# The first weight chunk of a decoder kernel in two transfers, keys and values ahead of query and gate

## The chip, the cores and the metric

The kernel runs on all eight cores of one Trainium2 chip. Each core has a TensorE (PE) for matrix products, a VectorE (DVE), a ScalarE (ACT), a GpSimd (POOL) and a SyncE (SP) that issues most transfers; sixteen DMA engines move data between the chip's memory and the core's own. The engines run side by side, each in its own order, and wait for one another through semaphores. The metric is the device time of the slowest core in microseconds.

## What is computed

A decoder step on `x` of shape (4, 512, 512): two layers of retention and feed-forward, a quantized linear expert, and a gated feed-forward with a router. The head of the program, with which the change deals, is the input norm, the layer norm and the first layer's retention:

```python
def msr(x, Wq, Wk, Wv, Wg, Wo, gg, gb, D):
    q = (x @ Wq).reshape(b, s, HEADS, HEAD)
    k = (x @ Wk).reshape(b, s, HEADS, HEAD)
    v = (x @ Wv).reshape(b, s, HEADS, HEAD)
    scores = jnp.einsum('bnhd,bmhd->bhnm', q, k) * D
    y = jnp.einsum('bhnm,bmhd->bnhd', scores, v).reshape(b, s, H)
    y = group_norm(y, gg, gb)
    return jax.nn.silu(x @ Wg) * y @ Wo
...
for i in range(L):
    xn = layer_norm(x, ln_gamma, ln_beta)
    ret = msr(xn, Wq[i], Wk[i], Wv[i], Wg[i], Wo[i], gn_gamma[i], gn_beta[i], D) + x
    rn = layer_norm(ret, ln_gamma, ln_beta)
    x = gelu(rn @ W1[i] + b1[i]) @ W2[i] + b2[i] + ret
...
x = x + attn(layernorm(x));  x = x + xattn(layernorm(x), ...);  x = x + ffn(layernorm(x), ...)
```

## The kernel before

Two cores share a batch row; each holds all 512 tokens of it, as four tiles of 128 rows in `resid` (X), and gives one half of the result. Products are made in three passes: every fp32 operand is split into a high part (rounded to fp32r) and a low part (the rest), and `split_product` (L199) issues high by high, high by low and low by high (L202 to L204). So each weight needs two steps before TensorE can use it: the high part is a copy, the low part a subtraction.

The layer's heads come in four chunks of two heads. A chunk of input weights (`wa_attn`, 128 x 2048 fp32, 1 MB) holds four roles of 512 columns each in the order q, k, v, g. It lands in `raw_in` (rawA, two buffers), and its parts go to `w_in` (WA). The halves of its columns, 0 to 1023 ("first") and 1024 to 2047 ("rest", `WSPLIT`), have signals of their own: `wa_hi_first`, `wa_lo_first`, `wa_hi_rest`, `wa_lo_rest`. For the first chunk ScalarE makes the high parts and VectorE the low ones (`first_split_in`, L843 and L1157). For the second, GpSimd makes both parts of the first half (`split_in`, L1672, called at L1741), ScalarE the high and VectorE the low part of the rest (L849 and L1094).

The work goes in eight items per layer, `ITEMS` (L32): item 0 is chunk 0 with the first half of the tokens, item 1 chunk 1 with the same half, items 2 and 3 the same chunks with the second half, and so on. `attn_item` is written out on each engine by hand (L465 on TensorE, L897 on ScalarE, L1251 on VectorE, L1686 on GpSimd), and that order alone decides what runs when. On TensorE an item is: keys and values (`kv_rows`, 24 matmuls), queries (`role` 0, 12 matmuls), the values product of the item before, the turned keys, the scores, and the gate (`role` 3). The first tokens' keys times values give a state (`key_state`, L370) that VectorE sums (`sum_state`, L1240) and that is split into high and low (L955 and L1317) for the items of the second half; the values product of an item of the first half waits for that sum too, as both use bank 4.

Ahead of item 0 the first two tiles of x are normed on VectorE (`input_stats`, `input_var`, `input_rows`), turned on TensorE (L807) and scaled by ScalarE (`ln_affine`, L861, into `x_affine`), and VectorE splits them into `x_turned` (`ln_split`, L1148). `input_resid` (L1195) makes the residual from the same rows. The second half of x goes the same way with its rows made at the end of item 0 (L1319), turned in item 1 and first used by item 2; its product's second k pair waits for the second half of `ln_split`. TensorE runs matmuls on constants (`warm_up`, L795) where it has no work in the head.

SP's transfers leave in the order written (L283 to L296) on one queue: the two first tiles of x, chunk 0, the second half of x, six small constants (`masks_loaded`), chunk 1, and so on.

## Time and profile before

| | us |
|---|---|
| median of 3 runs | 525.06 |
| lowest run | 524.17 |
| the profiled execution, device time | 523.64 |
| its span, slowest core | 521.9 |
| TensorE busy in it | 498.3 (95%) |
| VectorE, GpSimd, ScalarE busy | 352.5, 243.3, 207.2 |

The profile is of one execution, on the core that was slowest. Times in its views count from the span's start. A row of the timeline gives the start, the duration, the engine, the line in the kernel's text, the operation, what it writes and reads, and how many equal ones follow each other; in brackets stands the idle time ahead and what ended it. The chain of waits goes back from the last instruction to what released each step. Matmuls overlap, so the time from one start to the next is the step, not the duration. The page shows the granted TensorE clock as a share of its full 2.4 GHz.

### The profile page before, as it was taken

What the parts mean: (1) busy time and instruction counts of PE and PEld (TensorE: products, weight loads), DVE (VectorE), ACT (ScalarE), POOL (GpSimd) and SP (SyncE); (2) the same over time, 40 slices, a digit from 0 to 9 for tenths busy, and PEclk for the clock granted to TensorE, in tenths of its full rate; (3) what the DMA queues carried; (4) which work ended last, traced back from release to release, by engine and by line L of the source; (5) the groups of instructions that cost most, each with busy time, mean ns of one, the idle gap of its engine ahead of it and who ended that gap; (6) DMA issues with size and microseconds to landing.
All of it is one profiled execution on the core that took longest, in us unless ns stands there. A gap on an engine that the chain in (4) does not pass through costs nothing.

```text
span 521.9 us, 8809 instructions; the slowest of 8 cores (520.5 to 521.9 us)
## 1 busy us (share of the span) xinstructions
PE 498.3 (95%) x3511; PEld 439.2 (84%) x3514; DVE 352.5 (68%) x579; ACT 207.2 (40%) x395; POOL 243.3 (47%) x178
## 2 busy tenths in 40 slices
PE   8799999999999999999999999999999888999997
PEld 3688998987999998989999888999986545999986
DVE  5667666767666264677666676577487995699883
ACT  3244555473433133445445645143431641342320
POOL 1522752683453365226725742652563701574751
PEclk9899999999999999999999999999999999999999
DMA  8603202524223002023007384204023000063521
GB/s 232 199 2 102 102 1 70 175 82 153 89 82 100 21 0 82 1 75 101 29 1 242 105 257 150 95 7 157 1 82 121 1 1 1 6 238 121 181 103 40
DMA packets 10344, 47.07 MB, mean 90 GB/s; under 512 B 1728, under 2 KB 2112, under 8 KB 5952
## 3 DMA queue, kind: packets, MB, share of 16 engines
q1 hardware_dynamic: 10016, 46.42, 27.3%
q8 instruction: 28, 0.46, 0.4%
q10 hardware_dynamic: 288, 0.09, 0.1%
q14 instruction: 12, 0.10, 0.1%
HBM read 45.99 MB, written 0.52 MB: 89 GB/s over the span
## 4 chain that ended last, share of the span: by engine, by line
PE 75%; DVE 10%; POOL 5%; issue 4%; ACT 3%; DMA 2%; SPq 0%; POOLq 0%; ACTq 0%; DVEq 0%
PE bank L202 22%; PE bank L204 21%; PE bank L203 21%; PE bank L439 2%; PE bank L396 2%; DMA raw_in<-wa_attn_dram 2%; DVE x_rows L1136 1%; PE bank L423 1%; POOL w_in L1669 1%; POOL y_rstd L1653 1%; POOL rstd L1658 1%; PE bank L383 1%; ACT w_out L859 1%; ACT x_affine L869 1%; DVE x_turned L1092 1%
## 5 line engine op out<-in xcount | busy, mean ns | idle before, releaser
L202 PE MATMUL bank<-x_turned,w_in 128*128 128x256 f32 x528 | 151.7, 287 | 2.3 <-DVE x_turned L1092 1.8
L203 PE MATMUL bank<-x_turned,w_in 128*128 128x256 f32 x528 | 149.4, 283 | 0.0
L204 PE MATMUL bank<-x_turned,w_in 128*128 128x256 f32 x528 | 149.4, 283 | 0.0
L202 PEld LDWEIGHTS bank<-x_turned,w_in 128*128 128x128 f32 x528 | 101.2, 192 | 5.8 <-issue 2.5
L1649 POOL TENSOR_TENSOR ffn_hidden<-hidden,one 128x512 fp32r<-128x512 f32 x41 | 51.4, 1257 | 111.7 <-ACT hidden L977 76.0
L203 PEld LDWEIGHTS bank<-x_turned,w_in 128*128 128x128 f32 x528 | 101.2, 192 | 0.7
L204 PEld LDWEIGHTS bank<-x_turned,w_in 128*128 128x128 f32 x528 | 101.2, 192 | 0.0
L1092 DVE TENSOR_TENSOR ffn_hidden<-hidden,ffn_hidden 128x512 fp32r<-128x512 f32 x41 | 53.8, 1322 | 48.0 <-POOL ffn_hidden L1649 48.0
L202 PE MATMUL bank<-w_out,ffn_hidden 128*128 128x512 f32 x164 | 64.8, 395 | 0.0
L203 PE MATMUL bank<-w_out,ffn_hidden 128*128 128x512 f32 x164 | 64.0, 390 | 0.0
L204 PE MATMUL bank<-w_out,ffn_hidden 128*128 128x512 f32 x164 | 63.9, 390 | 0.0
L1678 POOL TENSOR_TENSOR w_in<-raw_in,w_in 128x1024 fp32r<-128x1024 f32 x24 | 62.2, 2590 | 1.9
L977 ACT ACTIVATE hidden<-bank,params 128x256 f32<-128x256 f32 x64 | 30.2, 474 | 69.4 <-PE bank L204 69.3
L1649 POOL TENSOR_TENSOR w_in<-raw_in,one 128x1024 fp32r<-128x1024 f32 x24 | 46.3, 1930 | 14.3 <-DMA raw_in<-wa_attn_dram 8.9
L1092 DVE TENSOR_TENSOR w_in<-raw_in,w_in 128x1024 fp32r<-128x1024 f32 x24 | 43.8, 1827 | 4.6 <-ACT w_in L853 2.6
L202 PE MATMUL bank<-w_in,x_turned 128*128 128x256 f32 x128 | 38.1, 298 | 4.5 <-DVE x_turned L1092 4.4
L859 ACT ACTIVATE w_out<-raw_out 128x1024 fp32r<-128x1024 f32 (+2 forms) x25 | 30.0, 1199 | 26.5 <-PE bank L204 26.5
L1092 DVE TENSOR_TENSOR w_out<-raw_out,w_out 128x1024 fp32r<-128x1024 f32 (+2 forms) x27 | 36.9, 1366 | 1.5 <-ACT w_out L859 1.4
L204 PE MATMUL bank<-w_in,x_turned 128*128 128x256 f32 x128 | 36.8, 287 | 0.0
L203 PE MATMUL bank<-w_in,x_turned 128*128 128x256 f32 x128 | 36.7, 287 | 0.0
L204 PEld LDWEIGHTS bank<-w_out,ffn_hidden 128*128 128x128 f32 x164 | 30.8, 188 | 6.7
L202 PEld LDWEIGHTS bank<-w_out,ffn_hidden 128*128 128x128 f32 x164 | 30.9, 188 | 6.1 <-issue 0.4
(234 smaller groups left out, 910.4 us busy)
## 6 DMA issues: line engine op xcount, KB each, us to landing
raw_in<-wa_mlp_dram SPq DMA_DIRECT2D x9, 1024.0 KB, 7.3
raw_in<-wa_attn_dram SPq DMA_DIRECT2D x8, 1024.0 KB, 6.8
raw_in<-wa_ffn_dram SPq DMA_DIRECT2D x8, 1024.0 KB, 9.5
raw_out<-wb_ffn_dram SPq DMA_DIRECT2D x8, 1024.0 KB, 6.5
raw_out<-wb_mlp_dram SPq DMA_DIRECT2D x9, 512.0 KB, 4.9
raw_out<-wb_attn_dram SPq DMA_DIRECT2D x8, 256.0 KB, 3.3
quant_area_attn<-quant_w_dram SPq DMA_DIRECT2D x1, 1024.0 KB, 7.0
quant_area_attn<-x_rows_dram SPq DMA_DIRECT2D x1, 1024.0 KB, 13.2
```

Of the source, the lines that this page charges most:

```text
L202: pe.matmul(out_, wh, vh, start=start, stop=False)
L203: pe.matmul(out_, wh, vl, start=False, stop=False)
L204: return pe.matmul(out_, wl, vh, start=False, stop=stop)
L383: mm = pe.matmul(bank[4][:, 0:4 * HEAD], kR[:, part, t, :], v, start=(t, part) == (0, 0), stop=(t, part) == (HT - 1, 1))
L396: mm = pe.matmul(bank[2 + r][:, j * HALF:HALF + j * P], kT[rows, n % 2, kp, keys], qT[rows, n % 2, qp, rest], start=(kp, qp) == (0, 0), st ...
L423: mm = pe.matmul(o[:, rest], vH[:, n % 2, t, r, :, :].rearrange("p s n -> p (s n)"), S_diag[:, r, 0, cols], start=t == 0 and h == 0, stop= ...
L439: mm = pe.matmul(bank[5][:, at_:at_ + HEAD], yT[:, r, t * P:(t + 1) * P], centre[:, :], start=True, stop=True)
L859: act.activation(WB[:, g % 2, 0, 0:n], rawB[:, g % 2, 0:n], ACT.Copy).then_inc(s["wb_hi"], 1)
L977: act.activation(hid[:, ft, :], bank[ft][:, 0:HALF], ACT.Gelu_apprx_tanh, bias=b1[:, l * CHUNKS + c, ft:ft + 1]).then_inc(s["f_gelu"], 1)
L1092: return dve.tensor_tensor(dst, full, f(hi), ALU.subtract)
L1649: return pool.tensor_tensor(hi, full, one[:, 0:1].to_broadcast([P, n]), ALU.mult)
L1678: pool.tensor_tensor(WA[:, g % 2, 1, 0:WSPLIT], rawA[:, g % 2, 0:WSPLIT], f(WA[:, g % 2, 0, 0:WSPLIT]), ALU.subtract).then_inc(s["wa_lo_fi ...
```

## The change

The first chunk comes by two transfers: the 1024 columns of k and v (signal `raw_kv`), then the 512 of q and the 512 of g (`raw_in0`). The splits go by the same halves. VectorE's low part of q and g stands behind the norm's split, and `input_resid` behind that. The second half of x is issued behind chunk 1, and its statistics and variance move into item 0. Chunk 1's first half gets its high part from ScalarE, between the key copy and the query copy of item 0, and only its low part from GpSimd. The state of item 0 (product, sum, high and low part) moves into item 1. Eight of the eighteen warming matmuls ahead of item 0 go.

```diff
+FIRST_LEAD = 512
 def out_columns(g):
...
-raw_in0 raw_in1 raw_out0 raw_out1
+raw_kv raw_in0 raw_in1 raw_out0 raw_out1
...
+        def key_value_roles(ap):
+            return ap[:, FIRST_LEAD:FIRST_LEAD + WSPLIT].rearrange("p (r n) -> p r n", r=2)
+        def query_gate_roles(ap):
+            return ap.rearrange("p (r n) -> p r n", r=4)[:, 0:4:3, :]
         def hl(ap, *i):
...
             for t in range(HT):
                 sp.dma_start(X[:, t, :], x_rows[:, t, :]).then_inc(s[f"x_loaded{t}"], 16)
-            load_in(0)
-            sp.dma_start(X[:, HT:TT, :], x_rows[:, HT:TT, :]).then_inc(s["x_loaded2"], 16)
+            sp.dma_start(key_value_roles(rawA[:, 0, :]), key_value_roles(wa_attn[0])).then_inc(s["raw_kv"], 16)
+            sp.dma_start(query_gate_roles(rawA[:, 0, :]), query_gate_roles(wa_attn[0])).then_inc(s["raw_in0"], 16)
             for dst, src in ((dec[:, :, :, :, :].rearrange("p a b c d -> p (a b c d)"), decay),
                              (ident2[:, :], consts[:, P:P + HEAD]), (mask[:, 0:HALF], consts[:, P + HEAD:P + HEAD + HALF]),
                              (mask[:, HALF:SCORED], consts[:, P + HEAD:P + HEAD + P]),
                              (Rraw[:, :, :].rearrange("p k n -> p (k n)"), router), (own[:, :], own_half)):
                 sp.dma_start(dst, src).then_inc(s["masks_loaded"], 16)
             load_in(1)
+            sp.dma_start(X[:, HT:TT, :], x_rows[:, HT:TT, :]).then_inc(s["x_loaded2"], 16)
             load_out(0)
             load_out(1)
             for l in range(LAYERS):
...
             def attn_item(l, i):
-                if h == 0:
+                if n == 0:
+                    pe.wait_ge(s["wa_lo_first"], 1)
+                elif h == 0:
...
+                if n == 0:
+                    pe.wait_ge(s["wa_lo_rest"], 1)
+                if n == 1:
+                    key_state(0)
...
-                    key_state(n)
+                    if n:
+                        key_state(n)
...
-            warm_up(bank[0], 18)
+            warm_up(bank[0], 10)
...
             def first_split_in():
+                act.wait_ge(s["raw_kv"], 16)
+                act.activation(key_value_roles(WA[:, 0, 0, :]), key_value_roles(rawA[:, 0, :]), ACT.Copy).then_inc(s["wa_hi_first"], 1)
+                act.wait_ge(s["consts_loaded"], 16 * CONSTS)
+                ln_affine(0, 0, ATTN_LN_BANKS)
                 act.wait_ge(s["raw_in0"], 16)
-                act.activation(WA[:, 0, 0, 0:WSPLIT], rawA[:, 0, 0:WSPLIT], ACT.Copy).then_inc(s["wa_hi_first"], 1)
-                act.activation(WA[:, 0, 0, WSPLIT:2048], rawA[:, 0, WSPLIT:2048], ACT.Copy).then_inc(s["wa_hi_rest"], 1)
+                act.activation(query_gate_roles(WA[:, 0, 0, :]), query_gate_roles(rawA[:, 0, :]), ACT.Copy).then_inc(s["wa_hi_rest"], 1)
             def split_in(g):
...
+            def state_hi(n):
+                c = ITEMS[n % NI][0]
+                act.wait_ge(s["st_sum"], first_half_index(n) + 1)
+                act.activation(state[:, c % 2, :, 0, :], state_sum[:, :, :], ACT.Copy).then_inc(s["st_hi"], 1)
             def attn_item(l, i):
+                if n == 0:
+                    act.wait_ge(s["raw_in1"], 16)
+                    act.activation(WA[:, 1, 0, 0:WSPLIT], rawA[:, 1, 0:WSPLIT], ACT.Copy).then_inc(s["wa_hi_first"], 1)
...
+                if n == 1:
+                    state_hi(0)
...
-                if h == 0:
-                    act.wait_ge(s["st_sum"], first_half_index(n) + 1)
-                    act.activation(state[:, c % 2, :, 0, :], state_sum[:, :, :], ACT.Copy).then_inc(s["st_hi"], 1)
+                if n and h == 0:
+                    state_hi(n)
...
-            act.wait_ge(s["consts_loaded"], 16 * CONSTS)
-            ln_affine(0, 0, ATTN_LN_BANKS)
...
             def first_split_in():
-                low(WA[:, 0, 1, 0:WSPLIT], rawA[:, 0, 0:WSPLIT], WA[:, 0, 0, 0:WSPLIT]).then_inc(s["wa_lo_first"], 1)
-                split_in(0)
+                low(key_value_roles(WA[:, 0, 1, :]), key_value_roles(rawA[:, 0, :]),
+                    key_value_roles(WA[:, 0, 0, :])).then_inc(s["wa_lo_first"], 1)
+                ln_split(0, 0)
+                dve.wait_ge(s["wa_hi_rest"], 1)
+                low(query_gate_roles(WA[:, 0, 1, :]), query_gate_roles(rawA[:, 0, :]),
+                    query_gate_roles(WA[:, 0, 0, :])).then_inc(s["wa_lo_rest"], 1)
             def input_stats(idx, src, part):
...
+            def state_low(n):
+                c = ITEMS[n % NI][0]
+                dve.wait_ge(s["st_hi"], first_half_index(n) + 1)
+                low(state[:, c % 2, :, 1, :], state_sum[:, :, :], state[:, c % 2, :, 0, :]).then_inc(s["st_low"], 1)
             def attn_item(l, i):
...
+                if n == 1:
+                    sum_state(0)
...
                     norm_stats(resid(0), "ln", 2 * (2 * l + 1) + 1, eps=False)
                 dve.wait_ge(s["q_hi"], n + 1)
                 low(qT[:, n % 2, 1, :], bank[1][:, 0:HALF], qT[:, n % 2, 0, :]).then_inc(s["q_low"], 1)
-                if n == 0:
-                    input_var(HT, range(HT))
                 if i in SPLIT_IN_AT and i < NI - 1 and i:
                     split_in(chunk_of(2 * l, SPLIT_IN_AT[i]))
                 dve.wait_ge(s["k_hi"], n + 1)
                 low(kT[:, n % 2, 1, :], bank[0][:, 0:HALF], kT[:, n % 2, 0, :]).then_inc(s["k_low"], 1)
+                if n == 1:
+                    state_low(0)
+                if n == 0:
+                    dve.wait_ge(s["x_loaded2"], 16)
+                    input_stats(HT, resid(1), range(HT))
                 if i == 0:
                     split_in(chunk_of(2 * l, SPLIT_IN_AT[i]))
                 if n == 0:
+                    input_var(HT, range(HT))
                     dve.tensor_scalar(centre[:, :], ident2[:, :], -1.0 / HEAD, None, ALU.add).then_inc(s["centre_set"], 1)
                 elif i == 0:
                     add_out(l * NI - 1, "f_out", "f_added")
...
-                    if h == 0:
+                    if n and h == 0:
...
-                if h == 0:
-                    dve.wait_ge(s["st_hi"], first_half_index(n) + 1)
-                    low(state[:, c % 2, :, 1, :], state_sum[:, :, :], state[:, c % 2, :, 0, :]).then_inc(s["st_low"], 1)
+                if n and h == 0:
+                    state_low(n)
...
                 input_var(t, (t,))
             for t in range(HT):
                 input_rows(t, X, (t,))
+            first_split_in()
             for t in range(HT):
                 input_resid(t, X, (t,))
-            first_split_in()
-            ln_split(0, 0)
-            dve.wait_ge(s["x_loaded2"], 16)
-            input_stats(HT, resid(1), range(HT))
             for l in range(LAYERS):
                 for i in range(NI):
                     attn_item(l, i)
...
+                if n == 0:
+                    input_pow(HT, range(HT))
...
             for t in range(HT):
                 input_pow(t, (t,))
-            pool.wait_ge(s["ln_low"], KT // 2)
-            split_in(chunk_of(0, SPLIT_IN_AT[0]))
-            input_pow(HT, range(HT))
+            pool.wait_ge(s["wa_hi_first"], 2)
+            pool.tensor_tensor(WA[:, 1, 1, 0:WSPLIT], rawA[:, 1, 0:WSPLIT], f(WA[:, 1, 0, 0:WSPLIT]),
+                               ALU.subtract).then_inc(s["wa_lo_first"], 1)
             for l in range(LAYERS):
                 for i in range(NI):
                     attn_item(l, i)
```

ScalarE's order at the program's start, before: the copies of the raw weights (`w_in<-raw_in`), the four affines and the first copies of item 0.

```order
L846 ACTIVATE w_in<-raw_in 128x1024 [waits raw_in0]
L847 ACTIVATE w_in<-raw_in 128x1024
L869 ACTIVATE x_affine<-bank,params 128x256 [waits ln_turned,consts_loaded]
L869 ACTIVATE x_affine<-bank,params 128x256 [waits ln_turned] x3
L902 ACTIVATE k_rows<-bank 128x256 [waits a_kv]
L908 ACTIVATE attn_work<-bank 128x256 [waits a_q]
```

And now:

```order
L862 ACTIVATE w_in<-raw_in 128x1024 [waits raw_kv]
L888 ACTIVATE x_affine<-bank,params 128x256 [waits ln_turned,consts_loaded]
L888 ACTIVATE x_affine<-bank,params 128x256 [waits ln_turned] x3
L866 ACTIVATE w_in<-raw_in 128x2x512 [waits raw_in0]
L926 ACTIVATE k_rows<-bank 128x256 [waits a_kv]
L929 ACTIVATE w_in<-raw_in 128x1024 [waits raw_in1]
L935 ACTIVATE attn_work<-bank 128x256 [waits a_q]
```

The affines stand ahead of the second copy, which takes two pieces of 512 columns, and a copy that waits for chunk 1 (`raw_in1`) stands between the key copy (`k_rows`) and the query copy.

VectorE's order from the second normed tile on, before:

```order
L1192 TENSOR_SCALAR x_rows<-resid,mean_var,in_both 128x512 [waits in_scale]
L1199 TENSOR_SCALAR resid<-resid,mean_var,in_rstd 128x512 [waits ln_rows] x2
L1092 TENSOR_TENSOR w_in<-raw_in,w_in 128x1024 [waits wa_hi_first]
L1092 TENSOR_TENSOR w_in<-raw_in,w_in 128x1024 [waits wa_hi_rest]
L1153 CAST x_turned<-x_affine 128x2x256 [waits ln_affine]
L1092 TENSOR_TENSOR x_turned<-x_affine,x_turned 128x2x256 [waits ln_high]
L1153 CAST x_turned<-x_affine 128x2x256 [waits ln_affine]
L1092 TENSOR_TENSOR x_turned<-x_affine,x_turned 128x2x256 [waits ln_high]
```

And now:

```order
L1222 TENSOR_SCALAR x_rows<-resid,mean_var,in_both 128x512 [waits in_scale]
L1118 TENSOR_TENSOR w_in<-raw_in,w_in 128x1024 [waits wa_hi_first]
L1179 CAST x_turned<-x_affine 128x2x256 [waits ln_affine]
L1118 TENSOR_TENSOR x_turned<-x_affine,x_turned 128x2x256 [waits ln_high]
L1179 CAST x_turned<-x_affine 128x2x256 [waits ln_affine]
L1118 TENSOR_TENSOR x_turned<-x_affine,x_turned 128x2x256 [waits ln_high]
L1118 TENSOR_TENSOR w_in<-raw_in,w_in 128x2x512 [waits wa_hi_rest]
L1229 TENSOR_SCALAR resid<-resid,mean_var,in_rstd 128x512 [waits ln_rows] x2
```

The two residual operations moved from the front of this stretch to its end, and the second low part of the weights went behind the split of the normed rows.

VectorE from item 0's first mask to item 1's `v_decayed_rows`, before:

```order
L1238 TENSOR_TENSOR bank<-bank,causal 128x384 [waits a_diag]
L1248 TENSOR_REDUCE state_sum<-bank 64x64 [waits a_state]
L1248 TENSOR_REDUCE state_sum<-bank 64x64
L1238 TENSOR_TENSOR masked_scores<-bank,causal 128x384 [waits a_diag]
L1092 TENSOR_TENSOR attn_work<-bank,attn_work 128x384 [waits diag_hi]
L1092 TENSOR_TENSOR attn_work<-state_sum,attn_work 128x2x64 [waits st_hi]
L1189 TENSOR_TENSOR in_both<-in_rstd 128x2 [waits norm_pow]
L1192 TENSOR_SCALAR x_rows<-resid,mean_var,in_both 128x512 [waits in_scale]
L1192 TENSOR_SCALAR x_rows<-resid,mean_var,in_both 128x512
L1199 TENSOR_SCALAR resid<-resid,mean_var,in_rstd 128x512 [waits ln_rows]
L1199 TENSOR_SCALAR resid<-resid,mean_var,in_rstd 128x512
L1261 TENSOR_TENSOR v_decayed_rows<-bank,decays 128x256 [waits v_low,v_hi,k_copied]
```

And now:

```order
L1268 TENSOR_TENSOR bank<-bank,causal 128x384 [waits a_diag]
L1268 TENSOR_TENSOR masked_scores<-bank,causal 128x384 [waits a_diag]
L1118 TENSOR_TENSOR attn_work<-bank,attn_work 128x384 [waits diag_hi]
L1219 TENSOR_TENSOR in_both<-in_rstd 128x2 [waits norm_pow]
L1222 TENSOR_SCALAR x_rows<-resid,mean_var,in_both 128x512 [waits in_scale]
L1222 TENSOR_SCALAR x_rows<-resid,mean_var,in_both 128x512
L1229 TENSOR_SCALAR resid<-resid,mean_var,in_rstd 128x512 [waits ln_rows]
L1229 TENSOR_SCALAR resid<-resid,mean_var,in_rstd 128x512
L1296 TENSOR_TENSOR v_decayed_rows<-bank,decays 128x256 [waits v_low,v_hi,k_copied]
L1278 TENSOR_REDUCE state_sum<-bank 64x64 [waits a_state]
L1278 TENSOR_REDUCE state_sum<-bank 64x64
```

The state sum (`state_sum<-bank`) now stands behind item 1's `v_decayed_rows`, and the state's low part (`attn_work<-state_sum`) has left the stretch.

## Rows read from the trace of the kernel before

**Rows 1.** Page, part 1: the span.

```profile
span 521.9 us, 8809 instructions; the slowest of 8 cores (520.5 to 521.9 us)
```

**Rows 2.** Chain of waits, 0 to 70 us: start, us, engine, tile, line.

```profile
1.65 8.67 DMA raw_in<-wa_attn_dram
...
10.34 1.06 ACT w_in L846
11.43 2.36 DVE w_in L1092 x2
13.79 0.35 DVE x_turned L1153
...
17.12 0.21 PE bank L202
...
20.66 0.12 PE bank L202
...
40.20 0.35 PE bank L202
```

**Rows 3.** Table by stretch: us, busy of PE, PEld, DVE, ACT, POOL; clock, DMA share, GB/s.

```profile
10.00:15.00 5.00, 3.19 (x15) 1.30 (x14) 3.54 (x5) 3.82 (x6) 0.00 (x0) 1.00 1.00 299
15.00:20.00 5.00, 4.88 (x27) 4.71 (x28) 2.33 (x6) 0.28 (x1) 3.16 (x2) 0.67 1.02 244
```

**Rows 4.** Timeline, PE: start, us, line, tiles, count, in brackets idle before.

```profile
8.65 0.66 PE L807 MATMUL bank<-ident,x_rows 128*128 128x128 f32 x4 [0.19 <-DVE x_rows L1192]
...
9.14 4.05 PE L798 MATMUL bank<-warm 128*128 128x512 bf16 x18
...
15.00 0.36 PE L202 MATMUL bank<-w_in,x_turned 128*128 128x256 f32 x1 [1.81 <-DVE x_turned L1092]
...
23.38 0.91 PE L396 MATMUL bank<-attn_work 64*128 64x256 f32 x12 [0.92 <-DVE attn_work L1092]
...
31.20 0.28 PE L423 MATMUL bank<-attn_work 128*128 128x256 f32 x1
```

**Rows 5.** Timeline, ACT.

```profile
12.25 1.91 ACT L869 ACTIVATE x_affine<-bank,params 128x256 f32<-128x256 f32 x4
...
21.42 0.38 ACT L908 ACTIVATE attn_work<-bank 128x256 fp32r<-128x256 f32 x1 [1.32 <-PE bank L204]
...
33.20 0.58 ACT L891 ACTIVATE y_parts<-bank 128x512 f32<-128x512 f32 x1
...
33.95 1.93 ACT L869 ACTIVATE x_affine<-bank,params 128x256 f32<-128x256 f32 x4
```

**Rows 6.** Timeline, DVE and POOL.

```profile
16.76 1.89 POOL L1649 TENSOR_TENSOR w_in<-raw_in,one 128x1024 fp32r<-128x1024 f32 x1 [8.94 <-DMA raw_in<-wa_attn_dram]
18.73 2.38 POOL L1678 TENSOR_TENSOR w_in<-raw_in,w_in 128x1024 fp32r<-128x1024 f32 x1
...
22.82 0.42 DVE L1092 TENSOR_TENSOR attn_work<-bank,attn_work 128x256 fp32r<-128x256 f32 x1
23.66 1.23 DVE L1092 TENSOR_TENSOR w_in<-raw_in,w_in 128x1024 fp32r<-128x1024 f32 x1 [0.42 <-ACT w_in L853]
...
55.68 1.96 DVE L1092 TENSOR_TENSOR w_in<-raw_in,w_in 128x1024 fp32r<-128x1024 f32 x1
```

**Rows 7.** Table by stretch, VectorE alone: us, busy (count), clock, DMA share, GB/s.

```profile
15.83:17.42 1.59, 1.53 (x5) 0.79 1.08 224
22.17:22.82 0.65, 0.58 (x5) 1.00 0.15 63
23.24:32.46 9.22, 7.29 (x15) 1.00 0.02 4
27.05:27.69 0.64, 0.58 (x2) 1.00 0.12 26
29.05:29.98 0.93, 0.93 (x1) 1.00 0.00 0
```

**Rows 8.** DMA view of 2.0 to 6.5 us: packets and bytes moved.

```profile
DMA packets 631, 1.12 MB, mean 249 GB/s; under 512 B 192, under 2 KB 320, under 8 KB 568
```

## The prediction

> **What bounds the kernel now.** I read the page first: the span is 521.9 us [rows 1], and the profiled execution took 523.64 us, so 1.7 us lie around the span. Then the chain of waits, followed from the start [rows 2]. It tells where a change of the head can count. The chain begins with the first weight chunk, which lands at 10.32 (1.65 + 8.67), goes through ScalarE's high part of it (1.06) and both of VectorE's low parts (2.36), then through cast and low part of the normed rows, and reaches the first projection at 15.00. At 40.20, where the second k pair of item 2 starts, the chain comes to TensorE's matmuls and stays on them through the next items. So the head counts up to 40.2, and what is late there is late at the end; what comes earlier there comes earlier at the end, as every later wait hangs on this program's own work.
>
> Two further things stand in the head. TensorE waits 1.81 us before 15.00 for VectorE's x_turned, after eighteen warming matmuls [rows 4], and its granted clock, 1.00 in 10 to 15, has a mean of 0.67 in 15 to 20 [rows 3]: the step from one matmul to the next is 0.21 at 17.12 and 0.12 at 20.66 [rows 2], the levels of 1.2 and 2.4 GHz. And VectorE has 7.29 us of work in the 9.22 us between the end of item 0's key low part and the end of item 1's v_decayed [rows 7].
>
> **The change part by part.**
>
> *When k and v land.* The trace of before has no such transfer. From 2.0 to 6.5 us 1.12 MB moved [rows 8]: the first half of x (0.52 MB), the constants (0.09) and 0.5 MB, about half of chunk 0. So the half's bytes are through at about 6.5; below that it can't land. Above, it can't land after the whole chunk, 10.32. At the rate of that row (249 GB/s) the other half is through at about 8.6, and the whole landed 1.7 us behind that; the half, with half as many bytes on each engine to drift apart, I put at 7.6.
>
> *First projection.* ScalarE's copy then runs 7.6 to 8.7 and VectorE's low part (half of 2.36) 8.7 to 9.9. This no longer bounds: the eight transposes end at 8.65 + 0.66 = 9.31 [rows 4], and ScalarE's four affines (1.91 [rows 5], 0.48 each) start there and not behind both weight copies. Two are done at 10.3; from the cast's start to TensorE's start before took 15.00 - 13.79 = 1.21 [rows 2, 4], so the first matmul is at 11.6 and the second k pair about 1.07 later, at 12.7. A landing up to 8.4 changes nothing, since the low part still ends at 10.7 at most, and each us beyond costs less than one. Gain at the first matmul: 3.4. Ten warming matmuls (4.05 / 18 = 0.225 each) end at about 11.5, where the waiting ends; the eight removed ones cost nothing.
>
> *Clock.* With 0.1 and 0.35 us of idle instead of 1.81, I take 2.4 GHz. Then 18 matmuls by 0.119 end the projection at 14.8. Before, about 17 steps took 0.21 instead of 0.12: 1.55 us. Nearest row for what gaps do: a gap of 0.92 ahead of the scores at 23.38 [rows 4] left the clock at 2.4 GHz (steps of 0.12). The bounds are 0 and 1.55.
>
> *Query and gate columns.* They land at about 10.3, as the whole did; copy behind the affines 11.3 to 12.3, low part behind the norm's split 12.5 to 13.7. The query projection wants them at 14.8, so 1.1 us of cover; a landing later than 11.4 costs one for one. The residual's two operations that moved behind them end at 14.7, ahead of item 0's v_decayed at 15.4. The projection then ends at 16.25, and ScalarE's query copy, at 21.42 before [rows 5], can start at 16.45: gain 4.95 = 3.4 + 1.55.
>
> *Second chunk.* It landed at 16.76, where GpSimd's wait for it ends [rows 6]. The x half (0.52 MB) no longer stands ahead, which at the 299 GB/s of 10 to 15 us [rows 3] is 1.75 us: 15.0; bounds 14.7 (at 249 GB/s) and 16.76. GpSimd's rounding (1.89) goes; ScalarE does it in 1.06 between the key copy (ends 15.35) and the query copy (16.45), so it just fits. Queued behind its wait are all of ScalarE's later copies, query high, v high, key high and so TensorE's scores. GpSimd's subtraction (2.38) then ends at 18.8. The x half itself now has the bytes of the old order's second chunk ahead of and in it, so it lands at about 16.7, before VectorE wants it at 17.8; the six small constants come 1.75 earlier and nothing waits for them. SP issues one transfer more and waits for none of these.
>
> *VectorE up to item 1.* The low part of the key ran at 22.82 [rows 6] behind 0.65 of input variance that now lies later; now 17.45, gain 5.4. In the stretch behind it come 1.53 of statistics and 0.58 of variance, out go 0.58 of state sum and 0.93 of state low part [rows 7]: 7.29 + 0.60 = 7.9. Nothing in it waits if the state's wait is gone, so item 1's v_decayed ends at 25.8 instead of 32.46, and the state sum 0.6 later, 26.4. Between them, VectorE's low part of the second chunk ends at 20.6 and item 1's projection starts at 20.7.
>
> *What is late next.* Item 1's key, value, state and query matmuls end at 25.6; its values product needs the state sum and starts at 26.5 (31.20 before [rows 4], gain 4.7), a new wait of 0.9. It gives little away, as ScalarE had been late there: the product takes 1.0, the copy of y starts at 27.55 instead of 33.20, the key copy follows, and the affines of x's second half start at 28.4 instead of 33.95 [rows 5]. From there to item 2 the order is the old one. Gain at 28.4: 5.5. I take 0.3 off for VectorE beside GpSimd's subtraction, by the nearest rows, 1.96 beside such a subtraction against 1.23 without for the same low part [rows 6]; its bounds are 0 and 0.7.
>
> Sum: 3.4 + 1.55 + 0.45 (variance off the key) + 0.1 (state and order) - 0.3 = 5.2 us, against the profiled 523.64: 518.4. That execution lies 1.4 below the median of 525.06 and 0.5 below the lowest run, 524.17; from the middle of these three, 524.3, the forecast is **519.1 us**.
>
> *A rule against it.* The row shows five transfers (two of x, two of constants, the chunk) moving 1.12 MB in 4.5 us [rows 8]. The Trainium skill, DMA: Bandwidth & Descriptors, "Rules for kernel authors", asks for transfers of 1 MiB and more, and "Anatomy of one DMA" gives each about 2 us of fixed time (measured on another issue path). Were this paid in line, the second chunk would land at 17.0 and the sum be 3.6, an estimate from that page of the Trainium skill. Rival two has this mechanism, with a price from rows.
>
> **Rivals.**
> - *The clock falls all the same.* If k and v land after 9, the idle time ahead of the projection grows over 1 us and 1.55 comes back: gain 3.7, 520.6. For it speaks the row at 15.00 with the clock after it; against it that a gap of 0.92 cost nothing. In the Trainium skill, TensorE: Matmul & The Clock Gate, "HAM oscillation", a wait of TensorE for data is what lowers its clock for the burst behind it; the trace agrees at 15.00 and not at 23.38.
> - *The queue is no faster and the second chunk lands late.* At 16.76, as before, ScalarE's copy ends at 17.8 and the query copy with all behind it is 1.35 late: gain 3.9, 520.4. For it: 1.06 us fit with nothing to spare. Against it: half a megabyte fewer ahead.
> - *The change doesn't do what it says.* If the two parts' packets mix and both land at 10.3, copy to 11.4, low part to 12.6, cast and low part to 13.8, TensorE at 13.9: gain 1.1, little else, the clock falls after 2.4 idle: with 0.5 from the later order 1.6, 522.7. Against it: 0.5 MB of the chunk had moved by 6.5.
> - *Slower.* ScalarE's new wait for the second chunk stands in order ahead of the query copy. Each us of landing beyond 15.4 costs a us; it decides from 15.4 + 5.2 = 20.6 on. With a landing at 22, 525.7. The only row, 16.76 with more bytes ahead, speaks against it.
>
> **How the numbers follow.** Forecast, gain of 4.5 to 6 (518.3 to 519.8): 0.62. Clock falls: 0.15. Second chunk late: 0.12. No early landing: 0.05. Slower than before: 0.02. More than 6 (a landing and a clock as forecast, and no new wait at the values): 0.04. The range from 517.0 to 522.0 holds the first three and most of the last: it reaches down to a gain of 7.3 and up to one of 2.3, where both middle rivals come together. A change of 2%, 10.5 us, about what a measurement of this kernel can tell from none, would be twice the sum, more than the head has to give: faster 0.02, same 0.97, slower 0.01.
>
> **What would show it.** First projection at 11.6 with the second k pair at 12.7; granted clock 1.00 in 10 to 20; the query copy at about 16.5 with ScalarE not waiting for the second chunk; VectorE's key low part at 17.5; a wait of about 0.9 for the state sum ahead of item 1's values; item 2's second k pair at 34.9. Wrong would be: TensorE waiting for the query's low part, steps of 0.21, or ScalarE idle until the second chunk lands.

## The result and the profile after

The changed kernel takes 521.51 us in the median against 525.06. The ratio is 0.9937, with a 95% interval from 0.9925 to 0.9949: a gain of 3.3 us (2.7 to 3.9), two thirds of the 5.2 that were forecast. The medians also count a few slow executions (571 to 575 us), which the ratio leaves out. A second run of the same kernel gave 0.9943 [0.9928, 0.9958]. The profiled execution took 521.52 against 523.64, a gain of 2.1; the profiled execution of the kernel before lay 1.4 under its median.

Span and granted clock on the page after, which answer to [rows 1, 3]:

```profile
span 519.7 us, 8795 instructions; the slowest of 8 cores (517.5 to 519.7 us)
...
PEclk9999999999999999999999999999999999999999
```

The slowest core is now core 2. In the table by stretch of this core (columns as in [rows 3]) the clock stays at 2.4 GHz where it had 0.67:

```profile
10.00:15.00 5.00, 4.77 (x32) 3.52 (x31) 4.71 (x8) 2.30 (x4) 0.00 (x0) 1.00 0.99 285
15.00:20.00 5.00, 2.78 (x21) 2.04 (x19) 1.20 (x4) 2.67 (x7) 1.15 (x1) 1.00 1.02 377
```

The chain of waits, core 2, answers to [rows 2]. It no longer begins with the first chunk but with the second (issued at 6.17), goes through ScalarE's copy of it to the query copy, and then, but for one ScalarE copy at 24.80, stays on VectorE until item 1's values:

```profile
6.17 11.52 DMA raw_in<-wa_attn_dram
17.71 1.06 ACT w_in L929
18.77 0.27 ACT attn_work L935
...
21.59 1.41 DVE w_in L1118
...
25.98 1.64 DVE x_rows L1222 x2
...
28.65 0.33 DVE v_decayed_rows L1296
28.98 0.19 DVE state_sum L1278
...
29.78 0.36 PE bank L432
...
31.68 1.94 ACT x_affine L888 x4
...
37.94 0.36 PE bank L210
```

ScalarE's timeline shows where the time went. The copy of k and v waits until 8.28; that of the second chunk's first half waits 2.03 us, and the query copy behind it is late ([rows 5]: 21.42 before, 16.45 forecast):

```profile
8.28 1.06 ACT L862 ACTIVATE w_in<-raw_in 128x1024 fp32r<-128x1024 f32 x1 [5.13 <-DMA raw_in<-wa_attn_dram]
...
17.71 1.06 ACT L929 ACTIVATE w_in<-raw_in 128x1024 fp32r<-128x1024 f32 x1 [2.03 <-DMA raw_in<-wa_attn_dram]
18.68 0.37 ACT L935 ACTIVATE attn_work<-bank 128x256 fp32r<-128x256 f32 x1
```

On core 3, the fastest, the same copy finds the chunk there, and the span is 517.5 us:

```profile
15.70 1.06 ACT L929 ACTIVATE w_in<-raw_in 128x1024 fp32r<-128x1024 f32 x1
16.76 0.38 ACT L935 ACTIVATE attn_work<-bank 128x256 fp32r<-128x256 f32 x1
```

TensorE's timeline, core 2, against [rows 4]: the first matmul is where it was forecast, the values wait 1.68 instead of 0.9, and item 2's second k pair, the end of the head, is at 37.94.

```profile
11.81 0.36 PE L210 MATMUL bank<-w_in,x_turned 128*128 128x256 f32 x1
...
29.78 0.36 PE L432 MATMUL bank<-attn_work 128*128 128x256 f32 x1 [1.68 <-DVE state_sum L1278]
...
37.94 0.36 PE L210 MATMUL bank<-w_in,x_turned 128*128 128x256 f32 x1 [0.72 <-DVE x_turned L1118]
```

Slowest core against slowest core (core 0 before, core 2 after), us from the span's start:

| place | before | forecast | after | gain forecast | gain |
|---|---|---|---|---|---|
| first matmul | 15.00 | 11.6 | 11.81 | 3.4 | 3.2 |
| query copy | 21.42 | 16.45 | 18.68 | 4.95 | 2.7 |
| key low part | 22.82 | 17.45 | 19.66 | 5.4 | 3.2 |
| affines of x's second half | 33.95 | 28.4 | 31.68 | 5.5 | 2.3 |
| item 2, second k pair | 40.20 | 34.9 | 37.94 | 5.3 | 2.3 |

Of the 3.4 up to the first matmul 3.2 are there. Against the forecast, about 2 us are lost at the second chunk's copy and 1 us in VectorE's stretch behind it. The table sets two different cores side by side: from one profile to the other the spans of cores 0 to 7 fell by 3.3, 1.3, 2.0, 4.1, 2.2, 3.9, 3.0 and 2.5.

### The profile page after: what moved, and what is told of

The parts are those of the page before. It is cut to its first block, busy times and chain, and to the rows that moved or that the text cites. A ratio compares the mean times of both kernels' runs of the same rounds, so it can differ in the third digit from the quotient of the medians.

```text
span 519.7 us, 8795 instructions; the slowest of 8 cores (517.5 to 519.7 us)
## 1 busy us (share of the span) xinstructions
PE 494.7 (95%) x3506; PEld 436.7 (84%) x3506; DVE 352.6 (68%) x579; ACT 208.5 (40%) x396; POOL 241.5 (46%) x177
## 4 chain that ended last, share of the span: by engine, by line
PE 74%; DVE 10%; POOL 4%; issue 4%; ACT 3%; DMA 2%; SPq 1%; POOLq 0%; ACTq 0%; DVEq 0%
PE bank L210 22%; PE bank L211 21%; PE bank L212 21%; DMA raw_in<-wa_attn_dram 2%; PE bank L448 2%; PE bank L405 2%; DVE x_rows L1162 1%; PE bank L432 1%; POOL w_in L1706 1%; POOL y_rstd L1690 1%; POOL rstd L1695 1%; ACT w_out L878 1%; ACT x_affine L888 1%; SPq L299 1%; PE bank L392 1%
## 5 line engine op out<-in xcount | busy, mean ns | idle before, releaser
L1715 POOL TENSOR_TENSOR w_in<-raw_in,w_in 128x1024 fp32r<-128x1024 f32 x23 | 59.8, 2599 | 1.8
L1686 POOL TENSOR_TENSOR w_in<-raw_in,one 128x1024 fp32r<-128x1024 f32 x23 | 44.4, 1931 | 5.4 <-DVE x_turned L1118 5.4
L210 PE MATMUL bank<-w_in,x_turned 128*128 128x256 f32 x128 | 37.7, 294 | 3.0 <-DVE x_turned L1118 2.4
L212 PE MATMUL bank<-w_in,x_turned 128*128 128x256 f32 x128 | 36.2, 282 | 0.0
L211 PE MATMUL bank<-w_in,x_turned 128*128 128x256 f32 x128 | 36.1, 282 | 0.0
```

What stands on the lines that cost most here:

```text
L210: pe.matmul(out_, wh, vh, start=start, stop=False)
L211: pe.matmul(out_, wh, vl, start=False, stop=False)
L212: return pe.matmul(out_, wl, vh, start=False, stop=stop)
L1686: return pool.tensor_tensor(hi, full, one[:, 0:1].to_broadcast([P, n]), ALU.mult)
L1715: pool.tensor_tensor(WA[:, g % 2, 1, 0:WSPLIT], rawA[:, g % 2, 0:WSPLIT], f(WA[:, g % 2, 0, 0:WSPLIT]), ALU.subtract).then_inc(s["wa_lo_fi ...
```

## Experiments

Theory L: after the change the landing of the second chunk holds ScalarE, and ScalarE's order holds the query. Theory S: the moved state, with VectorE's order around it, holds item 1's values. Rival: the split of the first chunk is all of the gain. Each ratio is to the kernel before on the same chip; the mean span is over the eight cores of all executions compared (that of before: 522.2). Half an interval is 0.4 to 0.9 us, so a smaller difference between two of these kernels rests on their traces and mean spans, not on the ratios alone.

| kernel | ratio to before | gain, us | mean span |
|---|---|---|---|
| the change (both runs) | 0.9937 [0.9925, 0.9949], 0.9943 [0.9928, 0.9958] | 3.3, 3.0 | 518.8 |
| 1 copy behind the query | 0.9958 [0.9943, 0.9973] | 2.2 | 519.9 |
| 2 first chunk in one transfer | 0.9955 [0.9940, 0.9970] | 2.4 | 520.0 |
| 3 x's second half first | 0.9965 [0.9952, 0.9978] | 1.8 | 520.1 |
| 4 state back in item 0 | 0.9945 [0.9928, 0.9962] | 2.9 | 518.8 |
| 5 GpSimd rounds again | 0.9946 [0.9935, 0.9958] | 2.8 | 519.5 |
| 6 constants behind | 0.9927 [0.9912, 0.9941] | 3.8 | 518.4 |
| 7 residual behind | 0.9913 [0.9900, 0.9927] | 4.6 | 517.8 |
| 8 both 6 and 7 | 0.9925 [0.9908, 0.9943] | 3.9 | 517.4 |
| 9 as 6, one transfer | 1.0022 [1.0013, 1.0032] | -1.2 | 523.3 |
| 10 the split alone | 1.0008 [0.9999, 1.0016] | -0.4 | 522.2 |
| 11 constants behind but the decays, residual behind | 0.9898 [0.9881, 0.9915] | 5.4 | 517.1 |

**The change again**, as control.

> The changed kernel once more, as the measure for the runs beside it. In its first profile the second chunk landed between 15.7 and 17.7 us on the eight cores, and ScalarE's query copy ran between 16.8 and 18.7. Theory L (the late second chunk holds ScalarE on the slowest core): ratio to before 0.993 to 0.995 again, and the core with the latest query copy has the longest span. If the spread between cores is not what sets the end, spans and query copies are not ordered alike.

521.87 us. The copy of the second chunk starts at 16.2 to 17.9 on the eight cores, and the core with the latest (17.85) has the longest span, 519.7. The other seven lie within 518.6 to 519.1 and are not in the order of their copies: here only the latest landing sets the end.

**1. The copy behind the query.**

```diff
-  (behind the key copy)  if n == 0: wait raw_in1; copy WA[:, 1, 0, 0:WSPLIT]
+  (behind the kR copy)   the same
```

> ScalarE's copy of the second chunk's first half moves from ahead of the query copy to behind item 0's other copies, ahead of the copy of the same chunk's rest. Theory L: the query copy runs at 16.5 on every core, VectorE's key low part at 17.5; the second chunk's low part on VectorE then bounds item 1, which starts near 22 on the slowest core instead of 23.05; 0.8 to 1.5 us faster than the change, ratio near 0.991. Rival S (the state's new wait and VectorE's stretch ahead of it are what the sum lacked, not ScalarE's order): within 0.4 us of the change. A third way: the x half or the second chunk's low part is late in any order, and nothing moves.

A miss: 522.75 us, slower by about 0.9. The query copy did come at 16.6 to 17.3 on all cores. But the copy of the second chunk then starts at 17.8 to 18.5 whether or not the chunk has landed earlier, GpSimd's low part of it begins 1.1 later still, and so runs beside VectorE's low part of the other half. VectorE and GpSimd, core 3:

```profile
20.12 2.50 DVE L1118 TENSOR_TENSOR w_in<-raw_in,w_in 128x1024 fp32r<-128x1024 f32 x1 [0.36 <-DVE mean_var L1200]
...
19.16 2.38 POOL L1780 TENSOR_TENSOR w_in<-raw_in,w_in 128x1024 fp32r<-128x1024 f32 x1 [11.70 <-ACT w_in L947]
```

2.50 here and on three other cores, instead of 1.22 to 1.41, and item 1's projection starts at 22.7 to 23.1 (21.1 to 23.1 in the change). So the query copy is not all that the copy holds: the second chunk itself is on the path to item 1, and its copy belongs as early as its landing allows.

**2. The first chunk in one transfer**, all else as in the change.

```diff
-  dma_start(key_value_roles(rawA[:, 0, :]), ...); dma_start(query_gate_roles(rawA[:, 0, :]), ...)
+  load_in(0)
-  warm_up(bank[0], 10)
+  warm_up(bank[0], 18)
```

> Chunk 0 comes in one transfer again and ScalarE waits for the whole of it; eighteen warming matmuls instead of ten; all else as in the change. The first projection then starts near 13.9 instead of 11.8. Theory L: as ScalarE waits for the second chunk anyway on the slow cores, most of these 2 us are hidden there, and the run is 0.3 to 1.2 us slower than the change. Rival D (the split carries its whole 2 us to the end): 2 to 3.5 us slower, ratio near 0.999.

523.08 us. The mean span is 1.2 above the change's; the first matmul came at 13.7 to 14.2 on seven cores, 2 us later than with the split. So of those 2 us only about half reach the end, as theory L has it. The second chunk landed at 16.6 in the mean of the eight cores, and at 16.4 in the profile of the change on the same chip: here the split's extra transfer shows no delay. ScalarE on core 2: nothing waits for the second chunk.

```profile
17.72 1.05 ACT L928 ACTIVATE w_in<-raw_in 128x1024 fp32r<-128x1024 f32 x1
18.88 0.38 ACT L934 ACTIVATE attn_work<-bank 128x256 fp32r<-128x256 f32 x1
```

**3. x's second half ahead of the second chunk again.**

```diff
+  dma_start(X[:, HT:TT, :], ...)   (behind the first chunk)
   (six constants) load_in(1)
-  dma_start(X[:, HT:TT, :], ...)
```

> Only SP's order of the second half of x is undone: it is issued ahead of the six constants and the second chunk again; all else as in the change. Theory L: the second chunk lands about 1.0 to 1.8 us later, ScalarE waits as much longer, and the run is 0.8 to 1.8 us slower than the change, ratio near 0.996. If the landing does not hang on the bytes ahead: the same time as the change.

523.08 us, the mean span 1.3 above the change's, as theory L expects. The second chunk landed at 18.2 in the mean of the eight cores (16.0 and 16.4 in the two profiles of the change). The copy waits on six cores, until 18.1 to 19.7. A part of the loss is the clock's: 30 of the 40 cores compared have a mean clock under 0.998 (22 of 64 in the change); in the profile it falls on cores 3 to 7, between 20 and 28 us, behind TensorE's wait for the query. Core 6:

```profile
19.66 1.06 ACT L929 ACTIVATE w_in<-raw_in 128x1024 fp32r<-128x1024 f32 x1 [3.33 <-DMA raw_in<-wa_attn_dram]
```

**4. The state back in item 0.**

```diff
-  if n == 1: key_state(0)     (and its sum, high and low part in item 1)
+  key_state(n)                (and these in item 0 again)
```

> One part of the change is undone: the product of keys and values that makes item 0's state, its sum and its two parts stand in item 0 again. In the change's trace item 1's values wait 1.6 to 1.7 us for this sum, which VectorE makes behind the second half's rows (1.62 us) and the update of its residual (1.00). Theory S (the moved state costs part of the gain): the wait goes, item 1's values start up to 1.6 us earlier, and the time is 0.8 to 1.6 us below the change's (521.5 to 521.9). Theory L (the landing of the second chunk holds the start, and VectorE's queue behind it only passes that on): the sum and the parts stand ahead of the second half's rows again, so these come later by about what the wait gives back; the time is within 0.6 us of the change's.

521.93 us: no difference. On core 0 the values' wait is gone, but the state's parts stand ahead of x's second half again, whose rows start at 26.84 (24.89 on the same core of the change), and the affines at 30.62 (30.54). The moved state cost nothing that its old place did not; theory S in this form falls.

```profile
25.72 1.01 DVE L1113 TENSOR_TENSOR attn_work<-state_sum,attn_work 128x128 fp32r<-128x128 f32 x1 [0.33 <-ACT attn_work L916]
26.65 0.15 DVE L1214 TENSOR_TENSOR in_both<-in_rstd 128x2 f32<-128x2 f32 x1
26.84 1.00 DVE L1217 TENSOR_SCALAR x_rows<-resid,mean_var,in_both 128x512 f32<-128x512 f32 x2
```

**5. GpSimd makes both parts of the second chunk's first half.**

```diff
-  act: if n == 0: copy WA[:, 1, 0, 0:WSPLIT]
-  pool: subtract
+  pool: split_in(chunk 1)   (round, then subtract)
```

> One part of the change is undone: GpSimd makes both parts of the second chunk's first half, and ScalarE no longer copies it ahead of the query copy. Theory L (ScalarE stands in the query's way until the second chunk has landed): the query copy starts where its projection ends, at 16.6 to 17.0 instead of 16.8 to 18.8 on the eight cores, and the scores 0.5 to 1.5 us earlier; but GpSimd's low part ends 1.9 + 2.4 to 2.6 us behind the landing at 16.4 to 17.7, so at 20.7 to 22.2, near where it ends in the change (21.2); the time is 0 to 0.6 us below the change's. Rival P (GpSimd's two passes come on the path, and slow VectorE beside them): item 1's projection starts later by 0.5 to 1.5 us and the time is 0.5 to 1.5 us above the change's.

522.34 us, the mean span 0.7 above the change's: between the two theories. The query copy is freed (16.4 to 17.3 on seven cores, as L says), but GpSimd's passes start at the landing and take 4.3, and VectorE's low part beside them 2.6 on three cores, as the rival says.

**6. Five constants behind the second chunk and x's second half**, the decays to ScalarE's queue.

```diff
+  sp: load_in(1); dma_start(X[:, HT:TT, :], ...)
   sp: ident2, two masks, router, own_half
-  sp: load_in(1); dma_start(X[:, HT:TT, :], ...)
-  sp: decays                   (counted with the masks)
+  act: decays                  (counted with the identity and params)
```

> One suspected wait is shortened: five of the six constants that stand ahead of the second chunk in the queue (241 KB) go behind the second chunk and x's second half; the decays (32 KB) go to ScalarE's queue. Theory L: the second chunk lands about 1.0 to 1.5 us earlier (241 KB at the 233 GB/s that the change's trace shows for 2.0 to 6.5 us is 1.0 us, and its issue comes 3.6 us earlier), ScalarE's copy of it waits on no core, the query copy starts at 16.4 to 17.2, x's second half is there 1 us earlier, and the time is 0.8 to 1.6 us below the change's. Theory S (the state's wait in VectorE's queue bounds): the wait of 1.6 us at item 1's values stays as it is and the time is within 0.4 us of the change's.

521.41 us, 0.5 to 0.8 better than the change by the ratios; less than expected. The landing is as expected: 14.8 in the mean of the eight cores, no core waits, and the copy starts at 15.2 to 16.2 (15.7 to 17.7 in the change). But the values still wait 1.6, as theory S had it, and on six cores the transposes of x now wait for the decays, here with the first matmul still at 11.4 to 12.4; experiment 8 shows what that can cost.

**7. The residual's update behind item 1's query low part.**

```diff
   input_rows(HT, resid(1), range(HT))
-  input_resid(HT, resid(1), range(HT))
   (item 1, behind q's low part)
+  if n == 1: input_resid(HT, resid(1), range(HT))
```

> One thing is moved that the change did not touch: VectorE's update of the residual's second half (2 instructions, 1.00 us), which stands ahead of item 1's decayed values and the state's sum, goes behind item 1's query low part, where VectorE then waits 1.85 us. Theory S: the state's sum comes 1.0 us earlier, the wait at item 1's values falls from 1.6 to about 0.6 us, and the time is 0.6 to 1.0 us below the change's. Theory L with all of the rest hidden (the values' wait has slack behind it, the affines of x's second half wait for something else): no change, within 0.3 us.

520.73 us, 1.3 to 1.6 us better than the change by the ratios (4.6 against 3.3 and 3.0) and 1.0 by the mean span. What bounds behind the landing is VectorE's order, and not the state's place in it: the update stood ahead of the sum and nobody waited for it. TensorE, core 3:

```profile
27.77 0.35 PE L432 MATMUL bank<-attn_work 128*128 128x256 f32 x1 [0.60 <-DVE state_sum L1278]
```

**8. Both.**

```diff
   (the edits of 6 and 7 together)
-  SyncE's masks count: 6 transfers, the decays first
+  SyncE's masks count: 5 transfers; ScalarE's count: 3, the decays last
```

> The two moves that helped, together: the constants behind the second chunk and x's second half, and the residual's update behind item 1's query low part. Alone they gave 0.5 to 0.8 us (landing) and 1.0 to 1.2 us (residual) by their ratios to the kernel before. If they lie one behind the other on one chain they add: 519.6 to 520.4 us, no core's copy of the second chunk waits, and the wait at item 1's values is about 0.6. If one hides the other, the time is that of the residual's move alone, 520.5 to 521.

Between 519.8 and 522.3 us, by the ratio no better than 7 alone, by the mean span 0.4 better. Four cores have the first matmul at 13.8 to 14.6 (core 5 below) and spans of 518.4 to 519.0, the others 11.8 to 12.5 and 516.4 to 517.2. The transposes wait for the count of ScalarE's queue, in which the decays now stand.

```profile
10.03 1.09 PE L822 MATMUL bank<-ident,x_rows 128*128 128x128 f32 x8 [3.60 <-DMA decays<-decays_dram]
```

**9. As 6, with the first chunk in one transfer.**

```diff
   (the edit of 6)
-  dma_start(key_value_roles(...)); dma_start(query_gate_roles(...)); warm_up(bank[0], 10)
+  load_in(0); warm_up(bank[0], 18)
```

> What the split of the first chunk is worth where the second chunk is not awaited: the constants stand behind the second chunk, and the first chunk comes in one transfer again with the warm-up back at 18. Theory L (in the change the late second chunk took back a part of what the split gave): the first matmul comes at 13.7 to 14.3 instead of 11.4 to 12.4, the query copy at 18.5 to 19.1 instead of 16.3 to 17.3, and the time is 1.6 to 2.4 us above that of the constants moved with the split kept (521.41), twice the 0.6 to 1.3 us that undoing the split cost in the change. Rival (the split is worth 1 us whatever the landing, and the rest of the gain is the order's): 0.6 to 1.2 us above.

526.3 us, but for its own reason: the decays, issued at 1.66, took 10.5 us to land, the transposes waited until 12.2 on the slowest core, and the first matmul came at 16.5 to 19.2. It doesn't tell what the split is worth where the second chunk is early; that stays open.

```profile
1.66 10.53 DMA decays<-decays_dram
```

**10. The split alone**, on the kernel before.

```diff
-  load_in(0)
+  (two transfers, their copies and low parts, ln_affine between the copies,
+   the first half's residual behind them, warm-up of 10)
```

> One part of the change alone on the kernel before: the two transfers of the first chunk with their own copies and low parts, the residual's first update behind them, and the short warm-up. The second chunk stays behind x's second half, GpSimd makes both its parts, and the variance and the state stay where they were. Theory L: the first matmul comes at 11.4 to 12.5 and the query copy at 16.5 to 17.5, but GpSimd's two passes over the second chunk begin at its landing, 16.8 to 18.1 as before, and end at 21.1 to 22.4, and the low parts of item 0's values and keys and the variance stand behind them; item 1's projection starts at 22.5 to 24; the time is 1.2 to 2.4 us below the kernel before (522.7 to 523.9). Rival A (the split is all of it): 3.0 to 3.6 below. Rival N (nothing is gained while the second chunk lands where it did): within 0.8.

525.59 us: nothing is gained. Theory L's numbers and rival A's miss, rival N's hold. The query copy comes at 17.4 to 18.2 on all cores, up to 3.8 us earlier than before, and TensorE then waits. GpSimd and TensorE, core 5:

```profile
19.33 1.89 POOL L1666 TENSOR_TENSOR w_in<-raw_in,one 128x1024 fp32r<-128x1024 f32 x1 [10.50 <-DMA raw_in<-wa_attn_dram]
21.30 3.20 POOL L1695 TENSOR_TENSOR w_in<-raw_in,w_in 128x1024 fp32r<-128x1024 f32 x1
24.47 1.00 POOL L1680 TENSOR_TENSOR in_rstd<-in_var_eps,minus_half 128x4 f32<-128x4 f32 x1
25.44 0.72 POOL L1710 TENSOR_TENSOR attn_work<-v_decayed_rows,attn_work 128x256 fp32r<-128x256 f32 x1
26.12 0.72 POOL L1716 TENSOR_TENSOR attn_work<-k_rows,attn_work 128x256 fp32r<-128x256 f32 x1
...
26.98 1.20 PE L392 MATMUL bank<-attn_work 128*128 128x256 f32 x4 [5.02 <-POOL attn_work L1716]
```

Second chunk, both its parts, the power for the variance, both low parts, state: one chain in GpSimd's order. From GpSimd's start to the state's sum it takes 8.55 or 8.56 us on four cores and 8.74 to 8.91 on the others, whatever the first chunk does. The kernel before had the same chain: on cores 1, 3, 4, 5 and 7 the two lie 8.57 or 8.58 apart. On core 1:

```profile
17.62 1.89 POOL L1649 TENSOR_TENSOR w_in<-raw_in,one 128x1024 fp32r<-128x1024 f32 x1 [8.11 <-DMA raw_in<-wa_attn_dram]
...
26.20 0.59 DVE L1248 TENSOR_REDUCE state_sum<-bank 64x64 f32<-64x128 f32 x2 [1.07 <-PE bank L383]
```

The other three were later: core 2 by a little (8.83 apart), core 6 (9.48) with a clock of 0.57 in 24 to 28, and core 0, whose rows the prediction read, by its first chunk and its clock (10.3).

One thing stays open here. In this profile SyncE issued the second chunk at 7.1 to 9.1 (6.3 to 7.0 before), and it landed at 17.8 in the mean, on two cores past 19 (17.4 before, at most 17.9). How much of the split's gain went there is not shown.

**11. The constants but the decays behind, the residual behind.** The decays stay in SyncE's queue right behind the first chunk, with a count of their own.

```diff
   (the edit of 7)
   sp: (first chunk) decays           (on a count that is free until the end)
+  sp: load_in(1); dma_start(X[:, HT:TT, :], ...)
   sp: ident2, two masks, router, own_half
-  sp: load_in(1); dma_start(X[:, HT:TT, :], ...)
```

> Both helpful moves again, without the wait that the first try of the constants brought in: there the 32 KB of decays went through ScalarE's queue, landed 6.7 to 10.5 us after their issue, and held TensorE's transposes of x, which wait for that queue's count (first matmul at 13.8 to 14.6 on four cores). Here the decays stay in SyncE's queue, right behind the first chunk and with a count of their own; the other five constants go behind the second chunk and x's second half; the residual's update stays behind item 1's query low part. Theory L (the second chunk's landing is what was late): the first matmul comes at 11.3 to 12.8 on all cores, none waits for the second chunk by more than 0.3 us, the query copy starts at 16.3 to 17.6, item 1's values wait 0.6, and the time is 519.2 to 520.2. If the landing is not on the path once the residual is moved: 520.4 to 521.0, as with that move alone.

519.66 us, 5.4 us under before (4.5 to 6.2): the lowest of all. No core's copy waits for the second chunk, the values wait 0.6, and the eight spans lie within 1 us:

```profile
span 517.8 us, 8795 instructions; the slowest of 8 cores (516.8 to 517.8 us)
...
16.97 1.05 ACT L929 ACTIVATE w_in<-raw_in 128x1024 fp32r<-128x1024 f32 x1
18.13 0.38 ACT L935 ACTIVATE attn_work<-bank 128x256 fp32r<-128x256 f32 x1
```

The first matmul came at 12.1 to 13.2 and the query copy at 17.0 to 18.1, both later than expected by about 0.5, since k and v landed as late as 9.7; the time expected was met all the same. The second chunk landed at 14.4 in the mean. Of the 0.8 us to kernel 7, 0.7 are in the mean span; the two intervals overlap.

## Why the prediction was right or wrong

- **The number.** The stated range held the time because its upper part had been drawn for both middle rivals together; the band that was given 0.62, 518.3 to 519.8, did not hold it. The gain came a good third short, and the steps below say where.
- **k and v land at 7.6, first matmul at 11.6**: 7.0 to 9.3 by core, 8.28 on the slowest, there with the first matmul at 11.81 and the second k pair at 12.87. Right in size, but not that a landing up to 8.4 changes nothing and later ones cost less than one for one. VectorE's cast stands behind the low part of these columns: landings at 7.00 and 7.71 both give 11.23, but 8.28, 8.81 and 9.29 give 11.81, 12.34 and 12.81, a us for each us.
- **Clock**: right in the stretch that the term is about. In both profiles of the change TensorE has 1.00 from 8 to 16 us on all cores and from 16 to 20 on all but one, where five of the eight cores of before had a mean of 0.86 from 8 to 20. But the rival came true further on, behind the new waits: on core 1 the clock is 0.66 in 28 to 32, behind a wait of 1.66 for the state's sum. Its query copy is 1.06 earlier than core 2's, and still its span is 519.6 against 519.7. Over the eight executions compared, 22 of 64 cores of the change had a mean clock under 0.998, and in five of the eight the slowest core was one of them. Such a core of the change was 0.7 to 0.8 us longer, one of before (273 of 408) 1.3. So the forecast that a new wait at the values "gives little away" left this price out. In kernel 7 it is 4 of 32 and in kernel 11 1 of 32, which is a part of their gain.
- **Second chunk lands at 15.0 and ScalarE's copy "just fits"**: this step failed. On the slowest core it landed at 17.7, and at 16.4 to 16.7 on three others that waited; ScalarE idle until it lands was the prediction's own sign of being wrong. The size of the move was not far off: from the profile of before to that of the change the landing (issue plus time to landing) came 2.1, 0.8, 0.1, 2.3, 0.5, 2.6, 0.6 and 2.2 earlier on cores 0 to 7, 1.4 in the mean against the 1.75 forecast, and on core 0, whose row was read, at 14.6. What failed is that one core stood for eight: core 0's landing was the earliest of before, where GpSimd's wait ended at 16.76 and at 17.1 to 18.1 on the others, and the move itself ranged from 0.1 to 2.6. Why it did is not shown. Rival two had the mechanism; at the price that the last rival names, a us for each us beyond 15.4, a landing at 17.7 takes 2.3 of the 5.2 and leaves 2.9. Experiment 3 makes the landing later and costs time. Experiment 6 makes it earlier and ends ScalarE's wait, for a gain within the intervals; experiment 11, with the residual moved too, has the lowest time.
- **VectorE beside GpSimd, 0.3 with bounds 0 and 0.7**: mis-sized, and outside its bounds. From the key low part's end to the end of item 1's v_decayed core 2 takes 8.9 us, 8.59 of it work, not 7.9. The second half's rows take 1.62 instead of 1.00, the variance's first step 0.69 instead of 0.16, the chunk's low part 1.41 instead of 1.23. That step makes the values' wait 1.68 instead of 0.9; with 1.0 for 0.3, 2.2 of the 2.9 are left, against the 2.1 measured between the two profiled executions. That they meet within 0.1 is luck, as the sum starts from core 0 and the measurement ends on core 2.
- **Variance off the key low part, 0.45**: right: from query copy to key low part it was 22.82 - 21.42 = 1.40 us before and is 0.98 now.
- **State and order, 0.1**: the state's place is worth nothing (experiment 4). But the order is not a small term: the split's 3.4 is worth nothing without it (experiment 10), since on five of eight cores GpSimd's chain behind the second chunk bounded, not the first chunk. The terms of the sum were not independent; they add in full only for core 0, on which the first chunk stood last.
- **Other rivals**: on core 0, where k and v landed after 9, the clock did not fall; the two transfers do land apart, k and v at 7.0 to 9.3 and query and gate at 10.1 to 10.7; of the 2 us for one more transfer nothing shows in experiment 2; "slower" did not happen.

## What to carry to other kernels

With eight cores the slowest one counts, so read a landing on all of them before pricing a wait by it: the one row read here was the earliest of eight, and the spread of 1.3 us was a good part of the gain. Ask of each part of a change what it gives without the others: the chain that stands next in some engine's order takes back what it does not itself gain, and here the main part alone gave nothing. And look ahead of a new wait for work that nobody awaits: one residual update of 1.00 us out of the way gave about 1 us. A new wait that costs little by the sum can still cost TensorE's clock behind it, on some cores and not on others.

## What the runs showed of the hardware

**A small VectorE operation can last until GpSimd's ends.** In the change (core 2) the variance's first step, 0.16 elsewhere, ends at 23.61, and the GpSimd operation beside it at 23.59; that one takes 1.72 where it took 0.73 in others.

```profile
21.87 1.72 POOL L1736 TENSOR_TENSOR attn_work<-k_rows,attn_work 128x256 fp32r<-128x256 f32 x1
...
22.92 0.69 DVE L1207 TENSOR_SCALAR in_var_eps<-mean_var 128x2 f32<-128x2 f32 x1
```

In experiment 10 an operation of 0.18 took 2.33, until 24.56, where GpSimd's subtraction ended at 24.50. The Trainium skill, SBUF — State Buffer, "SBUF: two separate sides", says that the two engines share a pair of ports, which, for certain VectorE operations, one of them holds for a whole instruction while the other is blocked. The trace agrees: in both cases the two ends lie within 0.06 us.

**A second queue with little in it does not make a small transfer fast.** 32 KB of decays in ScalarE's queue, behind two transfers of 64 and 28 KB, took 6.7 us (kernel 6, core 0), 8.3 (kernel 8, core 5) and 10.5 (kernel 9, core 1) while SyncE's queue moved the weights; in SyncE's queue, behind the first chunk, they took 7.6 in the change (core 2) and 8.7 in kernel 11 (core 4). The Trainium skill, DMA: Bandwidth & Descriptors, "Queues, rings and completion order", has each DMA engine take turns between its queues by whole packets; that fits rows of 256 bytes taking turns with far longer ones, but no run here shows the turns themselves.

**The same wait does not always cost the clock.** In the profile of the change TensorE waits 1.66 us for the state's sum on core 1 and 1.68 on core 2; behind it the clock is 0.66 in 28 to 32 on core 1 and 1.00 in 30 to 35 on core 2. What decides is not shown.
